# Preparing the weights of attention and feed-forward, and the first maxima, inside the projection phase of a transformer layer

### What does this kernel compute?

```python
x = L0_attn_h                                    # (8, 1024, 512) float32
# attention: 16 heads of 32, causal
qvk = (layernorm(x) @ Wqvk).reshape(b, s, 3, H, HD)
q, v, k = qvk[:, :, 0], qvk[:, :, 1], qvk[:, :, 2]
weights = softmax((einsum('bshi,bthi->bsth', q, k) + mask) / sqrt(512), axis=2)
x = x + layernorm(einsum('bsth,bthi->bshi', weights, v).reshape(b, s, d) @ Wo)
# feed-forward: 512 -> 2048 -> 512
hidden = layernorm(x) @ W1 + b1
imag = w_imag * sin(theta + hidden * 0.1)
phase = cos(theta) * w_real + sin(theta) * w_imag
act = relu(hidden + phase * imag * 0.1)
x = x + layernorm(act @ W2 + b2)
```

### What does the change do?

The block that prepared Wo, the 39 maxima items ahead of attention and the weight preparation ahead of the feed-forward phase are gone. The projection phase does their work in its last eight chunks, which are no longer in the loop but written out. SyncE loads nine pieces (Wo, four of W1, four of W2; 128x2048 float32 each) twice, through three slots: in chunks 8 to 10 DVE takes the largest value of each, in chunks 12 to 14 ScalarE and DVE split each into halves. Wo's halves stay in SBUF; those of W1 and W2 are stored to DRAM and loaded by the feed-forward phase, quarter by quarter. The largest values cross the partitions through DRAM instead of by products. Chunks 8 and 9 also do the phases' arithmetic. Before the stores of chunk 14 SyncE issues the loads of the first two attention units, and in chunk 15 the 39 maxima items of the first unit run between the projection's groups, on two PSUM banks (`pt`), three or four after each group. Constants and the tiles that attention starts from are allocated for the whole kernel.

```diff
...
+PIECES_W = 9
+LIMIT = {0: 0, 1: 1, 2: 1, 3: 1, 4: 1, 5: 2, 6: 2, 7: 2, 8: 2}
+JOB_M = (1, 5, 9)
+MAX_CHUNK, SCALE_CHUNK, SPLIT_CHUNK = 8, 11, 12
+VEC_CHUNK = 8
...
+def store_max(sp, units, b):
+    for part in range(2):
+        sp.dma_start(units.qp[b][KQ + part:KQ + part + 1, :, :], units.nm[:, part, :]).then_inc(units.nm_stored, 16)
+def score_piece(pe, units, out, b, m):
+    i, half_, heads, n = PIECES[m]
+    diagonal = half_ == i // TPC
+    for s, h in enumerate(heads):
+        last = pe.matmul(out[:, s * n:(s + 1) * n], units.qp[b][0:KQ, h, i * P:(i + 1) * P],
+                         units.kp[b][0:KQ, h, half_ * CH:half_ * CH + n], start=(s == 0), stop=not diagonal,
+                         skip_group_check=True)
+    if diagonal:
+        for s in range(len(heads)):
+            last = pe.matmul(out[:, (s + 1) * n - P:(s + 1) * n], units.identb[:, :], units.mask_q[:, :],
+                             start=False, stop=True, skip_group_check=True)
+    return last
+def turn_maxima(pe, units, out):
+    return pe.transpose(out[0:HPG * QT, 0:P], units.mx[:, :, :].rearrange("p h i -> p (h i)"), units.ident[:, :])
+def piece_maximum(dve, units, src, m, number):
+    qt, half_, heads, n = PIECES[m]
+    hh = slice(heads[0], heads[-1] + 1)
+    out = units.mx[:, hh, qt] if qt < TPC else units.mx2[:, hh, qt - TPC, half_]
+    dve.tensor_reduce(out, src[:, 0:n * len(heads)].rearrange("p (h n) -> p h n", n=n), AX_X, ALU.max
+                      ).then_inc(units.released, 1)
+    if m == len(PIECES) - 1:
+        dve.wait_ge(units.released, number)
+        dve.tensor_reduce(units.mx[:, :, TPC:QT], units.mx2[:, :, :, :], AX_X, ALU.max).then_inc(units.max_ready, 1)
+def negative_maxima(dve, units, src, v):
+    dve.tensor_scalar(units.nm[:, 0, :], src[0:HPG * QT, 0:P], -1 / MS, None, ALU.mult).then_inc(units.nm_hi, 1)
+    dve.wait_ge(units.nm_hi, v + 1)
+    dve.scalar_tensor_tensor(units.nm[:, 1, :], src[0:HPG * QT, 0:P], -1 / MS, units.nm[:, 0, :], ALU.mult,
+                             ALU.subtract).then_inc(units.released, 1)
...
+def qkv_phase(nc, x, w_qvk, w_o, w1, w2, vectors, weights, units, qk_parts, v_parts):
...
+    FIRST_PIECES = (3, 3, 3, 3, 3, 3, 3, 3, 4, 4, 4, 3)
+    LOAD_CHUNK = 14
+    SLOTS = 3
+    PEELED = 4
...
+        def first_items(n, m):
+            if n != NCH - 1:
+                return []
+            at = sum(FIRST_PIECES[:m])
+            return list(enumerate(AHEAD))[at:at + FIRST_PIECES[m]]
+        def job_at(n, m):
+            if m not in JOB_M:
+                return None
+            for first, chunk in ((0, MAX_CHUNK), (PIECES_W, SPLIT_CHUNK)):
+                if 0 <= n - chunk < PIECES_W // len(JOB_M):
+                    return first + len(JOB_M) * (n - chunk) + JOB_M.index(m)
+            return None
...
+                def load_piece(job):
+                    if SLOTS <= job < PIECES_W + SLOTS:
+                        sp.wait_ge(piece_max, job - SLOTS + 1)
...
+                def store_piece(job):
+                    piece = job - PIECES_W
+                    if piece > 0:
+                        sp.wait_ge(piece_lo, piece + 1)
+                        sp.dma_start(weights.parts[piece - 1], halves[:, piece % 2]
+                                     ).then_inc(piece_stored[piece % 2], 16)
+                def pieces(n, m):
+                    job = job_at(n, m - 2)
+                    if job is not None:
+                        if job >= PIECES_W:
+                            store_piece(job)
+                        if job + SLOTS < 2 * PIECES_W:
+                            load_piece(job + SLOTS)
...
+                def first_units():
+                    for s in stored:
+                        sp.wait_ge(s, 16 * (QK // STAGE) * CPB + START)
+                    for u in range(2):
+                        for c in range(CPB):
+                            load_qk(sp, units, qk_parts, 0, u, c, True)
+                            load_qk(sp, units, qk_parts, 0, u, c, False)
+                    sp.wait_ge(v_stored, 16 * CPB + START)
+                    for u in range(2):
+                        load_v(sp, units, v_parts, 0, u)
+                    for t in range(2):
+                        load_x(sp, units, x.rearrange("b (t p) d -> b t p d", p=P), 0, t)
...
+                                 ).then_inc(vec_loaded, 16)
                 load(1, 1)
-                with sp.Fori(0, BATCH - 1) as i:
+                with sp.Fori(0, BATCH - PEELED) as i:
                     for e in range(2):
                         sp.wait_ge(tr_done, KT * (2 * i + e) + KT)
                         load(2 * i + e + 2, e)
                         store(i, e)
-                for e in range(2):
-                    store(BATCH - 1, e)
+                for job in range(SLOTS):
+                    load_piece(job)
+                for i in range(BATCH - PEELED, BATCH):
+                    for e in range(2):
+                        if i < BATCH - 1:
+                            sp.wait_ge(tr_done, KT * (2 * i + e) + KT)
+                            load(2 * i + e + 2, e)
+                        if 2 * i + e == LOAD_CHUNK:
...
+                store_max(sp, units, 0)
+                for n in range(2):
+                    sp.wait_ge(piece_stored[n], 16 * (PIECES_W // 2))
                 for s in stored:
                     sp.wait_ge(s, 16 * (QK // STAGE) * NCH + START)
                 sp.wait_ge(v_stored, 16 * NCH + START)
+                sp.wait_ge(units.nm_stored, 32)
             @block.gpsimd
...
                                 transposed_lo(n + 1, 1 - e, m)
                             continue
+                        if isinstance(n, int):
...
                         dve.wait_ge(out_hi, MM * n + m + 1)
...
                                                      ).then_inc(out_lo, 1)
                         if m == 2 and not last:
                             ln_apply(n + 1, 1 - e)
+                        if isinstance(n, int):
+                            weights_at(n, m)
+                            first_maxima(first_items(n, m)[2:])
+                def first_maxima(items):
+                    for at, (what, piece) in items:
+                        dve.wait_ge(units.work_done, at + 1)
+                        if what == "piece":
+                            piece_maximum(dve, units, pt[:, at % 2], piece, at + 1)
+                        else:
+                            negative_maxima(dve, units, pt[:, at % 2], 0)
+                bias, th, wr, wi = (weights.vec[:, n, :] for n in range(4))
+                turns, thr, sin_a, cos_a, over, sin_t, cos_t = (tmp[:, n, :] for n in range(7))
...
+                def largest_of_all():
+                    dve.wait_ge(piece_max, PIECES_W)
+                    dve.tensor_reduce(tops[:, :], limits[:, :, :], AX_X, ALU.max).then_inc(tops_ready, 1)
+                def scales():
+                    dve.wait_ge(tops_loaded, 16)
+                    then(dve.tensor_reduce(pow2[:, :], all_tops[:, :, :].rearrange("p q w -> p w q"), AX_X, ALU.max))
+                    then(dve.tensor_scalar(pow2[:, :].bitcast(I32), pow2[:, :].bitcast(I32), EXPONENT, None,
...
+                def largest(job):
+                    which, col = LIMIT[job], (job - 1) % KT
+                    dve.wait_ge(piece_loaded[job % SLOTS], 16 * (job // SLOTS + 1))
+                    dve.tensor_reduce(limits[:, which, col:col + 1], slot(job), AX_X, ALU.max,
+                                      apply_absolute_value=True).then_inc(piece_max, 1)
+                def piece_low(job):
+                    piece = job - PIECES_W
+                    which = LIMIT[piece]
+                    dve.wait_ge(piece_hi, piece + 1)
+                    dve.scalar_tensor_tensor(split_piece(piece, 1), slot(job), scale[:, which:which + 1],
+                                             split_piece(piece, 0), ALU.mult, ALU.subtract).then_inc(piece_lo, 1)
+                def weights_at(n, m):
+                    if n == VEC_CHUNK and m == 3:
+                        reduce_angles()
+                    if n == VEC_CHUNK + 1 and m == 3:
+                        coefficients()
+                    if n == SCALE_CHUNK and m == 1:
+                        largest_of_all()
+                    if n == SCALE_CHUNK and m == 9:
+                        scales()
+                    job = job_at(n, m)
+                    if job is not None and job < PIECES_W:
+                        largest(job)
+                    job = job_at(n, m - 1)
+                    if job is not None and job >= PIECES_W:
+                        piece_low(job)
                 dve.sem_inc(out_lo, MM)
...
+                        act.wait_ge(vec_step, ANGLES)
+                        act.activation(tmp[:, 5, :], tmp[:, 2, :], ACT.Sin).then_inc(angles_done, 1)
+                        act.activation(tmp[:, 6, :], tmp[:, 3, :], ACT.Sin).then_inc(angles_done, 1)
```

(199 more changed lines are left out.)

436 lines of the change are left out of this document (207 added, 229 removed).

### Where does the old version spend its time?

One profiled execution on the slowest core, in us unless ns is written; L12 is line 12 of the kernel. 1 busy time (PEld: TensorE's weight loads), 2 busy tenths in 40 slices (PEclk: granted clock), 3 DMA queues, 4 the chain that ended last, 5 costly groups with the idle time before them and its releaser, 6 DMA issues. The chain is left out here.

```text
span 3582.9 us, 78215 instructions
## 1 busy us (share of the span) xinstructions
PE 3246.1 (91%) x29997; PEld 1878.0 (52%) x29997; DVE 2240.6 (63%) x4221; ACT 2105.8 (59%) x2516; POOL 1333.6 (37%) x766
## 2 busy tenths in 40 slices
PE   6999996989888889889898845999999999999998
PEld 2444442666666666667676722444444444444443
DVE  5444444777676777667676536666666666666665
ACT  2222221988888887979797924445445445445543
POOL 0000001888888897979797920000000000000000
PEclk9999996999999999999999967999999999999999
DMA  3344324122222222222213031000000000000000
GB/s 128 116 134 136 129 102 113 51 66 73 62 85 62 76 70 77 58 85 60 81 56 90 28 111 52 24 24 24 24 23 23 23 23 23 23 23 23 24 24 24
DMA packets 183098, 219.97 MB, mean 61 GB/s; under 512 B 15184, under 2 KB 129936, under 8 KB 182288
## 3 DMA queue, kind: packets, MB, share of 16 engines
q1 hardware_dynamic: 182800, 215.83, 19.1%
HBM read 130.84 MB, written 84.41 MB: 60 GB/s over the span
## 5 line engine op out<-in xcount | busy, mean ns | idle before, releaser
L949 POOL TENSOR_TENSOR a_prob_lo<-a_prob,a_prob_hi 128x2048 f16<-128x2048 f32 (+2 forms) x448 | 1192.1, 2689 | 249.9 <-ACT a_prob_hi L840 247.9
L870 DVE TENSOR_REDUCE a_mx<-a_pw 128x1 f32<-128x512 f32 (+3 forms) x1216 | 753.3, 657 | 165.7 <-PE a_pw L717 122.4
L830 ACT ACTIVATE a_prob<-a_pst,a_lift,a_exp_scale 128x1024 f32<-128x1024 f32 (+1 forms) x640 | 707.3, 1121 | 185.1 <-PE a_pst L770 97.6
L1387 PE MATMUL f_py<-f_w,f_act 128*128 128x512 f16 x3072 | 706.6, 380 | 20.2 <-DVE f_work L1153 12.8
L1377 PE MATMUL f_ph<-f_xT,f_w 128*128 128x512 f16 x3072 | 707.3, 380 | 0.0
L840 ACT ACTIVATE a_prob_hi<-a_prob 128x2048 f16<-128x2048 f32 (+2 forms) x448 | 582.7, 1301 | 0.0
L1325 ACT ACTIVATE f_hidden_work<-f_ph,f_turn,f_fold 128x512 f32<-128x512 f32 x256 | 199.0, 777 | 596.4 <-PE f_ph L1377 595.7
L712 PE MATMUL a_pw<-a_kp,a_qp 96*128 96x512 f16 (+3 forms) x1536 | 469.6, 342 | 75.0 <-DVE a_mx L870 58.4
L1108 POOL TENSOR_TENSOR f_ve<-f_mv,f_eps 128x4 f32<-128x4 f32 x32 | 9.0, 282 | 1384.5 <-DVE f_mv L1134 1384.5
L792 PE MATMUL a_acc<-a_vt,a_prob_hi 128*128 128x33 f16 x9216 | 468.4, 179 | 44.7 <-POOL a_prob_lo L949 24.4
L792 PEld LDWEIGHTS a_acc<-a_vt,a_prob_hi 128*128 128x128 f16 x9216 | 435.9, 97 | 125.3 <-DVE a_o L889 27.9
(11 more groups left out here) (170 smaller groups left out, 3526.0 us busy)
## 6 DMA issues: line engine op xcount, KB each, us to landing
qk_parts<-q_stage SPq DMA_DIRECT2D x128, 256.0 KB, 2.1
a_qp<-qk_parts SPq DMA_DIRECT2D x192, 128.0 KB, 2.6
a_kp<-qk_parts SPq DMA_DIRECT2D x192, 128.0 KB, 2.8
v_parts<-q_vstage SPq DMA_DIRECT2D x16, 1056.0 KB, 5.1
a_vt<-v_parts SPq DMA_DIRECT2D x32, 528.0 KB, 4.4
q_x<-in_L_attn_h_dram SPq DMA_DIRECT2D x16, 1024.0 KB, 7.7
a_xr<-in_L_attn_h_dram SPq DMA_DIRECT2D x64, 256.0 KB, 2.9
x<-a_y SPq DMA_DIRECT2D x64, 256.0 KB, 2.1
```

The costliest lines, as they stand in the source:

```text
L830: act.activation(prob[:, k % PR, :, off:QC], pst[:, k % 2, :, off:QC], ACT.Exp, scale=exp_scale[:, :], bias=lift[:, :]).then_inc(exp_done, 1)
L870: dve.tensor_reduce(out, src, AX_X, ALU.max).then_inc(released, 1)
L949: pool.tensor_tensor(prob_lo[:, first % HR:first % HR + steps, :, off:QC], prob[:, first % PR:first % PR + steps, :, off:QC], prob_hi[:, f ...
L1387: last = pe.matmul(py[:, t, :], act_r[:, f % AR, b, t * P:(t + 1) * P], w2s[:, a, f, :], start=(f == 0 and j == 0), stop=(f == NF - 1 and ...
```

### How fast was the old version?

| | |
|---|---|
| median of 3 runs | 3590.53 us (3587.5 to 3594.74) |
| profiled execution, its own time / span | 3584.82 us / 3582.9 us |
| TensorE (PE) busy | 3246.1 us (91%) |
| DVE / ScalarE (ACT) / GpSimd (POOL) busy | 2240.6 / 2105.8 / 1333.6 us |
| one maxima reduction, L870 (mean of 1216) | 657 ns |
| first instruction of the block that prepares Wo | 573.17 us |
| first instruction of the feed-forward phase | 2131.24 us |
| mean granted TensorE clock | 0.956 of full speed |

### Did it help?

The kernel now needs 1.7% less time.

The changed kernel takes 3528.12 us (median of 4 runs, 3526.53 to 3543.42) beside 3590.98 us; the ratio is 0.9834, with a 95% interval of 0.9805 to 0.9863. The predicted time was 3525 us. The profiled executions took 3584.82 us (before, 6.2 us under the median) and 3528.89 us (after).

A forecast was written before the change was run, and what follows sets the result against it. The prediction took TensorE to bound the projection and feed-forward stages and to idle at the two seams between stages. Its sum was 3590.5 - 33 - 33 + 1 = about 3525 us, range 3508 to 3544.

The forecast's parts named there:

- Second seam: Start of the feed-forward phase: first hidden product near 2153 us, first output product near 2170 instead of 2203.45; 33 us saved.
- the load of the halves: Feed-forward start: 8.4 MB, half in 1 KB pieces at 242 GB/s, the rest at 387; b2 lands near 2165 us.
- First seam, the maxima and the block's end: Between projection and attention: 57.9 us becomes 8.5; maxima add 9.8 us of products and 7 of waits; 33 us saved.
- First seam, the projection beside the weight work: Projection chunks 8 to 14: six PSUM banks cover the weight work; 1 us charged for the vectors' transpose.
- the way to the other side: SyncE's one in-order queue stalls TensorE 9 us in each of eight written-out chunks: about 3597 us; chance of slower 0.02.

### Why was the prediction right in its time, and where one step of it was wrong?

**The main cause, shown.** The kernel went from 3590.98 to 3528.12 us mainly because the preparation of W1, W2 and the phases left the start of the feed-forward phase. From that phase's first instruction to its first output product it took 72.2 us before and 34.6 us after. With the old preparation put back there alone, the stretch took 70.4 us and the kernel 3574.05 us, 46 of the 63 us that the change had saved.

**Second seam: right, a little too low.** The forecast was a first hidden product 22 us after the phase's start and 33 us saved. Measured: 22.4 us and 37.6 us. The mis-sized term was the load of the halves. I took 242 GB/s for the half of them that comes in 1 KB pieces, which put b2, awaited by DVE, near 34 us after the phase's start. The profile after shows 369 to 388 GB/s in every 5 us from 2120 to 2145 us, and DVE could scale b2 29.2 us after the start. From there to the first output product it was 5.4 us, where the forecast had 5:

```profile
2120.00:2125.00 5.00, 3.24 (x10) 0.50 1.05 388
...
2140.00:2145.00 5.00, 1.33 (x3) 0.78 0.97 369
```

(Columns: window, length, DVE busy, granted clock, DMA share, GB/s.) DVE's own row:

```profile
2143.61 0.48 DVE L1457 TENSOR_SCALAR f_b<-f_b,w_fold 128x512 f32<-128x512 f32 x1 [6.71 <-DMA f_b<-in_L_ffn_b_dram]
```

**First seam, the maxima and the block's end: right.** Forecast: 8.5 us left between the last projection product and attention, and 16.8 us more in the last chunk (9.8 of products, 7 of waits). Measured: 7.8 us and 17.7 us. With the maxima put back ahead of attention the kernel took 3545.51 us: done alone they take 32.1 us, at half clock from first to last, and TensorE's weight loads wait for DVE in 34 places, 19.2 us in all.

**First seam, the projection beside the weight work: wrong.** The prediction said that six PSUM banks cover the weight work of chunks 8 to 14, for 1 us in all, and 33 us would be saved at the seam. The seam and the last chunk did give 32.4 us (57.9 - 7.8 - 17.7), but 24.1 us were lost ahead of them, so that attention started only 8.3 us earlier. Chunk 14, the last but one, took 19.8 us more: 16.7 us of gap in TensorE, the rest mostly products at half clock behind it. Another 4.3 us went ahead of chunk 14 (0.9 at the start for the vectors, the rest in short waits). The cause is SyncE's order of issue: 28 loads for attention stand ahead of chunk 14's first store, which comes 24.9 us after the first of them, while ScalarE has four staging buffers. With the same loads issued three at a time between the stores the gap is gone and the kernel takes 3516.11 us. I had counted DVE's busy time (203.92 of 440 us), and named SyncE's order only as the way to the other side, at 9 us in each of eight chunks. It acted in one chunk, with 20 us.

The weight pieces add to that gap. Without W1's and W2's pieces, the loads still in one block, it was 8.2 us instead of 16.6; with the pieces and the loads spread there was none. So the held-back stores make the gap, and the pieces' traffic doubles it. How the pieces do that was not taken apart: with them the block of loads took SyncE 24.8 us instead of 19.8.

**Why the sum still fitted.** Up to attention's start the forecast was 32 us saved (33 less 1) and 8.3 came, 24 us too few. The second seam gave 4.6 us more than forecast, the rest of the feed-forward phase 1.4 us, and attention was 8.5 us shorter in the profiled runs. The medians moved 7 us more than the profiled spans (62.9 against 55.8), as the profiled execution of the kernel before was 6.2 us faster than its median. The last three are in none of the prediction's reasons: the time was right by luck of errors that cancel.

**Attention's 8.5 us: the clock, for a reason left open.** The code of its steady work is the same. The windows from attention's first product to the feed-forward phase's first instruction (us, busy PE, PEld, DVE, ACT, POOL, granted clock, DMA share, GB/s), of before and of after:

```profile
624.99:2131.24 1506.25, 1320.98 (x20943) 980.28 (x20943) 1013.64 (x2039) 1245.60 (x1152) 1248.31 (x641) 0.94 0.23 67
```

```profile
616.67:2114.42 1497.75, 1313.00 (x20943) 970.91 (x20943) 1013.48 (x2039) 1246.32 (x1153) 1248.31 (x642) 0.95 0.23 67
```

The same 20943 products kept TensorE busy for 8.0 us more before, at a lower granted clock, while the busy times of DVE, ScalarE and GpSimd agree within 1 us. So the 8.5 us goes with products that ran at half clock. The clock differs between executions: in the profiled runs of the five kernels that share the new attention code the stretch took 1493.4 to 1504.5 us, with TensorE busy for 1307.97 us in the shortest and for 1322.06 us in the longest, where it was 1320.98 us in the kernel before. Why the clock fell more often in one run than in another, and whether the old code has a share in it, was not settled by these runs.

### What carries over to other kernels?

Work taken out of a seam where every engine waits is worth its chain there (37.6 of 72.2 us at this kernel's second seam), if the place that it moves to has real slack. That slack must be checked for the engine that issues the transfers too: here a block of loads ahead of a stage's stores cost 19.8 us, though every compute engine's busy share left room. Spread prefetches between the stores that free the staging buffers. Where they stay in one block, other bulk traffic beside them adds to the wait (8 us here); with the loads spread it cost no gap. The Trainium skill's page "DMA: Bandwidth & Descriptors", section "Issuing engines are not separate DMA queues", adds that moving such loads to another issuing engine would save only issue time, since all share the same DMA engines. Here it was the issue that came late, by 24.9 us; no run here tried another engine.

### What was not expected of the hardware?

- The 24 Q/K loads, 1 KB pieces into 32 partitions each, moved 218 to 232 GB/s with the DMA engines full (520 to 534 us; V's loads began to mix in at 528). The loads of weight halves into 128 partitions, half of them in 1 KB pieces too, moved 369 to 388 GB/s.
- The block of loads was slow to issue as well: the two loads of x's tiles took SyncE 4.03 us and the two of V 4.43, where one such load took 0.34 us and 0.43 us in attention. The 24 Q/K loads took 16.0 us; in attention three of them took about 1.3, which makes some 10 us by an estimate. Full DMA engines alone do not explain it: with the loads spread, a store was issued in 0.38 us at 512.83 us, at a DMA share of 1.06. What does was not tested.
- A gap of 16.7 us in TensorE cost more than itself. The granted clock was 0.56 and 0.50 of full speed in the windows 530 to 540 and 540 to 550 us, and the next 12 products took 5.21 us instead of 2.75. The Trainium skill, page "TensorE: Matmul & The Clock Gate", section "HAM oscillation — how this bites in real kernels", describes this for waits on DMA: the work after such a wait starts at the halved clock. The trace agrees: TensorE waited here for DVE, which waited for ScalarE, and ScalarE for a store.
